# Causal mask of a softmax attention: added by VectorE together with the diagonal block's row maximum, instead of by a product on TensorE

### What does this kernel compute?

```python
q = (x @ w_q).reshape(b, n, 16, 64) / sqrt(64)     # k likewise, v without the scale
dot = jnp.einsum('bqhd,bkhd->bhqk', q, k)
dot = jnp.where(causal, dot, -inf)                  # causal: lower triangle of 1024 x 1024
att = jax.nn.softmax(dot, axis=-1)
out = jnp.einsum('bhqk,bkhd->bqhd', att, v).reshape(b, n, 1024) @ w_u + b_u
```

### Which lines change?

VectorE adds the mask to the diagonal block in PSUM and takes that block's row maximum in the same instruction. A second instruction takes the maximum of the other columns (for i > 0), and a third joins the two and negates. The mask product on TensorE, its two bf16 constants and their casts are gone; the last score product signals that the scores are ready.

```diff
                     for part in (KH, KL):
-                        nc.tensor.matmul(S[h][:, a * P:b * P], Q2[:, u, h, i * P:(i + 1) * P],
+                        last = nc.tensor.matmul(S[h][:, a * P:b * P], Q2[:, u, h, i * P:(i + 1) * P],
                                          part[:, u, h, a * P:b * P], start=part is KH,
-                                         stop=part is KL and b != i + 1)
-                nc.tensor.matmul(S[h][:, i * P:(i + 1) * P], ident_bf[:, :], causal[:, :],
-                                 start=False, stop=True).then_inc(scores_ready, 1)
+                                         stop=part is KL)
+                        if part is KL and b == i + 1:
+                            last.then_inc(scores_ready, 1)
...
-                            nc.vector.tensor_reduce(out=negmax[:, i % 2, h:h + 1], in_=S[h][:, 0:(i + 1) * P],
+                            diag = S[h][:, i * P:(i + 1) * P]
+                            parts = partmax[:, i % 2, h, :]
+                            dve.nop(nofuse=True)
+                            nc.vector.tensor_tensor_reduce(out=diag, in0=diag, in1=causal_f[:, :], scale=1.0,
+                                                           scalar=EMPTY, op0=ALU.add, op1=ALU.max,
+                                                           accum_out=parts[:, 0:1]).then_inc(masked, 1)
+                            if i:
+                                nc.vector.tensor_reduce(out=parts[:, 1:2], in_=S[h][:, 0:i * P],
+                                                        op=ALU.max, axis=AX.X).then_inc(masked, 1)
+                            parts_before = 2 + 4 * (i - 1) + 2 * h if i else h
+                            dve.wait_ge(masked, (2 * j + u) * (4 * BT - 2) + parts_before + (2 if i else 1))
+                            nc.vector.tensor_reduce(out=negmax[:, i % 2, h:h + 1], in_=parts[:, 0:2 if i else 1],
                                                     op=ALU.max, axis=AX.X, negate=True).then_inc(max_ready, 1)
```

More of the change, by code:

```diff
@@ L217, in attention_a @@
         causal_f = sb("causal_f", [P, P])
-        causal = sb("causal", [P, P], BF16)
-        ident_bf = sb("ident_bf", [P, P], BF16)
         wv = sb("wv", [P, PAIRS, P])
@@ L238, in attention_a @@
         negmax = sb("negmax", [P, 2, 2])
+        partmax = sb("partmax", [P, 2, 2, 2])
         rowsum = sb("rowsum", [P, 2, BT, 2])
@@ L252, in attention_a @@
         cst_loaded = sem("cst_loaded")
-        cst_cast = sem("cst_cast")
+        masked = sem("masked")
         z_cleared = sem("z_cleared")
@@ L407, in _ @@
                 pair_fill(kind, half, 0, 0)
-            pe.wait_ge(cst_cast, 2)
             nc.tensor.matmul(O[:, :], OT[:, 0:P], OT[:, 0:GC], start=True, stop=True)
@@ L602, in _ @@
             dve.wait_ge(cst_loaded, 32)
-            nc.vector.tensor_copy(causal[:, :], causal_f[:, :]).then_inc(cst_cast, 1)
-            nc.vector.tensor_copy(ident_bf[:, :], ident[:, :]).then_inc(cst_cast, 1)
             def empty_dve(kind, half, par, j, u):
```

### Where does the old version spend its time?

The page is one execution under the profiler, slowest core; times in us unless marked ns, Lnnn a source line. Parts: engine busy times, 40 slices in busy tenths (PEclk is TensorE's granted clock), DMA queues, the critical chain, the costliest instruction groups (busy, mean ns, idle before and its releaser), DMA issues. The chain is left out here.

```text
span 1916.2 us, 38148 instructions
## 1 busy us (share of the span) xinstructions
PE 1487.7 (78%) x11790; PEld 1114.1 (58%) x11790; DVE 1099.6 (57%) x2200; ACT 874.2 (46%) x1922; POOL 791.3 (41%) x596
## 2 busy tenths in 40 slices
PE   4899999999999999999999999957333157473330
PEld 2677777777777777777777777745111035441110
DVE  5557666766765766676676666669322265682213
ACT  3466666666666666666666666613000012220000
POOL 2534533443453443344345344421456420305654
PEclk7899999999999999999999999977555579585555
DMA  7100000000000000000000000021233500303335
GB/s 238 38 17 15 15 30 15 15 30 15 15 23 22 15 15 30 15 15 30 15 15 16 29 15 15 15 57 38 49 67 56 112 16 1 90 20 56 67 55 143
DMA packets 93693, 74.59 MB, mean 39 GB/s; under 512 B 16160, under 2 KB 86144, under 8 KB 93408
## 3 DMA queue, kind: packets, MB, share of 16 engines
q1 hardware_dynamic: 81088, 63.17, 11.0%
q0 software_dynamic: 12576, 11.08, 4.2%
HBM read 36.21 MB, written 21.23 MB: 30 GB/s over the span
## 5 line engine op out<-in xcount | busy, mean ns | idle before, releaser
L579 ACT ACTIVATE probs<-S,negmax 128x640 f32<-128x640 f32 (+7 forms) x512 | 379.5, 741 | 348.0 <-DVE negmax L666 332.6
L666 DVE TENSOR_REDUCE negmax<-S 128x1 f32<-128x640 f32 (+7 forms) x512 | 385.9, 754 | 262.0 <-PE S L425 256.7
L718 POOL TENSOR_TENSOR KL<-KT,KH 64x1024 fp32r<-64x1024 f32 x132 | 323.9, 2454 | 105.8 <-ACT KH L538 90.6
L442 PE MATMUL TP<-ident,probs 128*128 128x128 f32 x2320 | 355.9, 281 | 8.5 <-ACT PT L555 7.9
L442 PEld LDWEIGHTS TP<-ident,probs 128*128 128x128 f32 x2320 | 257.2, 141 | 157.9 <-issue 143.8
L455 PE MATMUL O<-PT,V 128*64 128x128 f32 x4668 | 313.1, 279 | 0.0
L422 PE MATMUL S<-KH,Q 128*128 128x512 f32 (+3 forms) x768 | 302.2, 393 | 11.0 <-POOL KL L718 11.0
L711 POOL TENSOR_TENSOR Q<-QT,Q 64x1024 fp32r<-64x1024 f32 x66 | 156.6, 2372 | 363.3 <-ACT Q L538 339.5
L643 DVE COPY PT<-TP 128x512 f32<-128x512 f32 (+3 forms) x386 | 203.2, 554 | 151.8 <-PE TP L442 148.4
L455 PEld LDWEIGHTS O<-PT,V 128*64 128x64 f32 x4668 | 250.9, 137 | 20.5 <-issue 5.5
L422 PE MATMUL S<-KL,Q 128*128 128x512 f32 (+3 forms) x768 | 256.2, 346 | 0.0
(11 more groups left out here) (154 smaller groups left out, 2003.7 us busy)
## 6 DMA issues: line engine op xcount, KB each, us to landing
xb<-XT SPq DMA_DIRECT2D x32, 512.0 KB, 3.2
zbuf<-zero_tile SPq DMA_DIRECT2D x16, 528.0 KB, 5.6
w_f<-w_in SPq DMA_DIRECT2D x128, 64.0 KB, 2.2
z_f<-zbuf SPq DMA_DIRECT2D x16, 512.0 KB, 7.2
wqk<-wqk_in SPq DMA_DIRECT2D x32, 128.0 KB, 2.0
table<-xn_f SPq DMA_DIRECT2D x8, 512.0 KB, 4.0
wu<-wu_in SPq DMA_DIRECT2D x33, 64.0 KB, 2.7
X<-x_in SPq DMA_DIRECT2D x4, 512.0 KB, 5.7
```

The source lines that it names most:

```text
L442: last = nc.tensor.transpose(TP[n % 2][:, (k - a) * P:(k - a + 1) * P], probs[:, h, pi % 2, k * P:(k + 1) * P], ident[:, :])
L579: nc.scalar.activation(probs[:, h, i % 2, 0:w], S[h][:, 0:w], ACT.Exp, bias=negmax[:, i % 2, h:h + 1], accum_out=rowsum[:, u, i, h:h + 1]) ...
L666: nc.vector.tensor_reduce(out=negmax[:, i % 2, h:h + 1], in_=S[h][:, 0:(i + 1) * P], op=ALU.max, axis=AX.X, negate=True).then_inc(max_read ...
L718: nc.gpsimd.tensor_tensor(KL[rows, par, h, :], KT[OWN[h], :], KH[OWN[h], par, h, :].bitcast(F32), ALU.subtract).then_inc(k_split, 1)
```

### What were the times without the change?

| what | value |
|---|---|
| median of 3 runs | 1918.67 us (1917.0 to 1919.72) |
| span of the profiled execution | 1916.2 us |
| mask products, first and last start | 54.8 and 1238.6 us |
| busy from 660 to 860 us: PE, DVE, ACT, POOL | 198.70, 135.50, 129.78, 84.92 us |
| granted TensorE clock from 660 to 860 us | 1.00 |
| first score product of head 0 of query block 5, in the pair shown | starts at 707.12 us |

### Did it help?

The edit cost 1.7% of the run time.

The kernel after took 1950.33 us (median; 1949.18 to 1952.19) against 1919.14 us before (median with one more run than in the table above), a ratio of 1.0168 with the interval [1.0154, 1.0183]: 31 us slower. The profiled execution's span is 1948.7 us, and the score products, which before ended with the mask products at 1238.6 us, now go on until 1271.5 us.

What follows compares the result with a forecast made beforehand. TensorE was taken to bound the attention stage, not alone: 1.7 to 2 us stalled against 1.8 saved per pair, 3 us gained to 6 lost over 32 pairs; with delayed exponentials 7 us lost, 1926 us, range 1888 to 1968.

Steps and rivals of the forecast that it cites:

- the side: Whole kernel: slower by over 0.2% at chance 0.52, within 0.2% at 0.12, faster by over 0.2% at 0.36.
- TensorE sets the time there, but not alone: Attention stage: TensorE, busy in 198.7 of every 200 us, sets the time, though not alone.
- What the product gives back: TensorE, attention stage: each removed mask product returns about 0.115 us, 59 us over 512, if nothing else comes to bind.
- What one maximum costs VectorE: VectorE: 0.31 us more busy time plus 0.1 us drain, 0.4 us per maximum, 200 us in all.
- the 0.1 us put down for draining between dependent instructions: VectorE, each three-instruction maximum: an estimated 0.1 us for the drain between dependent instructions, which no row prices.
- Where TensorE stalls: Query blocks 2 to 5: seven longer maxima add 2.8 us, stalling TensorE 1.7 to 2 us per pair of heads.
- the 7 us taken: Whole kernel: net loss of 7 us, from 3 us gained to 6 us lost over 32 pairs, plus a little for exponentials.
- the prediction's own slack: Query blocks 2 to 5: slack and gaps take about 1.1 us of the 2.8 us that longer maxima add.
- VectorE's other work in these blocks: Query blocks 2 to 5: VectorE also carries rescaling, casts and bias sums, so it lacks room there.
- The strongest way to the other side: Maximum costs under 0.3 us extra, mostly in slack; half the TensorE time returns: 1890 us; faster by over 0.2%: 0.36.

### Why was the prediction right about the side and too small in the amount?

**The main cause.** The loss comes from VectorE's longer maximum: with the three-instruction maximum put into the kernel before and the mask product kept, the kernel took 1967.95 us against 1915.17, 53 us more. The product alone, taken out with nothing in its place, gave back 21 us (1893.83 us). The two together, 52.8 - 21.3 = 31.5 us, are the 31.2 us measured for the change. The longer maximum delays the second head's exponential on ScalarE, the eviction of transposes stands behind that exponential in ScalarE's queue, and TensorE waits for the eviction: 62 us in 126 waits in the stage after, 7 us in 32 waits before. That the longer maximum costs the time is shown by its run; the way over the eviction is read from the waits in the traces, and no run moved the eviction.

**TensorE sets the time there, but not alone: right, and more so than was said.** TensorE counted as busy for 198.7 of every 200 us before. Yet cutting VectorE's two sums of the output projection in a pair of heads from 512 columns to one made the kernel before 20 us faster, with no TensorE work removed. A modelled busy share near 100% was no proof that TensorE never waited.

**What the product gives back: mis-sized.** The prediction read steps of 0.16 and 0.07 us behind two mask products and took 0.115 us each, 1.8 us per pair of heads and 59 us in all. A pair has 16 steps from the scores of one query block and head to the next. In the ten where nothing else binds they became 0.84 us shorter together, 0.084 us each, or 1.34 us for 16: 43 us in all for the 59 forecast. Of that even the product's removal alone kept only 0.6 us per pair, since the step from the first head of block 5 grew from 2.63 to 3.00 us, waiting.

**What one maximum costs VectorE: its parts right, its sum too high.** The forecast was 0.4 us more per maximum, 200 us in all. From the start of its first instruction to the end of its last, a maximum took 0.28 us more on average, 145 us in all: 0.25 to 0.27 us in 13 of the 16 places of a pair, 0.37 in two (0.82 to 1.19 us for the first head of block 4). The small joining reduction took 155 ns for the 152 forecast from another instruction, the fused one 295 ns for 286. What was too high is the 0.1 us put down for draining between dependent instructions, which no run shows: the gap before the joining reduction is 0.03 us, and the second reduction mostly starts 0.21 us behind the start of the fused instruction, before that one's 0.295 us are over. The fused instruction's second part in the trace, a read of its accumulator of 132 ns, was not foreseen and lies beside the reduction. VectorE was busy for 68% of the stretch from 660 to 860 us before, where the prediction says about 66%.

**Where TensorE stalls: the step that failed.** The prediction measured the slack from the end of the first head's exponential to the score product that needs its tile (0.5 us) and placed all stalls in query blocks 2 to 5. That path does bind once in a pair, before the scores of block 4: its slack fell from 0.51 to 0.14 us, and TensorE waits 0.2 us there, 6.5 us in all. The path that binds for the most part is another one, from the second head's maximum over its exponential to ScalarE's eviction of the transposes (the 62 us). It also binds outside blocks 2 to 5: the step from the first head of block 0, where the eviction of block 7 is due, grew from 2.20 to 2.63 us, and the one of block 6 from 2.67 to 2.89. A pair lost 1.08 us though the product gave back 1.34, so the stalls make 2.42 us per pair, for 1.7 to 2 us forecast.

**The side came out right with some luck.** The net is 1.08 us lost per pair, for 0.1 us gained to 0.2 us lost: 35 us over the 32 pairs of the trace, for the 7 us taken. The range, 1888 to 1968 us, holds the 1950 us, and slower was the likelier side at 0.52. But three sizes were wrong, and not all to one side: the product's return, the price of a maximum and the stalls. With the measured 0.30 us per maximum in blocks 2 to 5, the prediction's own slack (1.1 us, of which only the 0.5 us is read from a row) and the measured return of the product, its sum would be 7 x 0.30 - 1.1 = 1.0 us stalled against 1.34 us given back, 11 us gained. The too-high price of the maximum stood in for the stalls that were not seen.

**The queue and the loop: the first named, the second missed.** That VectorE's other work in these blocks would make it worse holds for a part: with VectorE's two sums of the output projection cut to one column in both kernels, the change costs 23 us instead of 31, with some 5 us of uncertainty. Not foreseen was that VectorE's longer loop stands still at each return, 3.3 us every second pair. With the loop written out in both kernels the change costs 21 to 23 us. Most of each stop lies in slack: the pair that holds it is only 0.37 us longer. The Trainium skill, in "Runtime: NRT & Kernel Launch", section "Instruction fetch mechanics", says that a taken branch to an instruction outside the small window that an engine holds has to wait for a fetch. The trace agrees: the instruction queue moved 92 packets after, for 16 before, and 43 in the kernel after with VectorE's loop written out, and the stop is at the loop's return alone and gone with the loop. That the stop is this fetch is not shown beyond that.

**The strongest way to the other side** was an extra cost under 0.3 us per maximum that mostly falls into slack, with half of TensorE's time coming back (1890 us). Its first half came true, with 0.28 us on average. Its second did not: the same longer maximum, put in with the mask product kept, lengthened six of a pair's 16 steps, by 0.11 to 0.50 us, and cost the 53 us above.

### What carries over to other kernels?

Moving work off the engine that looks full is worth only what the others let through. So follow one item through every queue behind the new work, each of which is worked off in order, and not only to the instruction that reads its result. Here the costly reader was an eviction that needed nothing of the maximum and merely stood behind the exponential that did. A fused instruction that splits a reduction pays for its parts each time (here 0.28 us on average, to save 0.08 us of TensorE), and a loop body that grows can bring a stop at its return.

### What did the runs show of the hardware beyond that?

VectorE's cast of Q (64x1024, fp32 to fp32r, in SBUF) took 0.69 us the one time that nothing of GpSimd ran beside it, but its median was 1.90 us before and 1.30 us after, though it is the same instruction. It ends 0.55 us behind GpSimd's subtraction, whenever it started. In the kernel before, GpSimd ends at 701.88 + 2.37 = 704.25 and the cast at 704.80:

```profile
701.88 2.37 POOL L711 TENSOR_TENSOR Q<-QT,Q 64x1024 fp32r<-64x1024 f32 x1 [9.77 <-ACT Q L538]
...
702.90 1.90 DVE L296 CAST Q<-QT 64x1024 fp32r<-64x1024 f32 x1
```

In the kernel after, 759.75 and 760.31:

```profile
757.39 2.36 POOL L717 TENSOR_TENSOR Q<-QT,Q 64x1024 fp32r<-64x1024 f32 x1 [8.86 <-ACT Q L535]
...
759.01 1.30 DVE L295 CAST Q<-QT 64x1024 fp32r<-64x1024 f32 x1
```

So the delay of the maxima ahead of this cast was taken back, 0.6 us per pair: the later cast had less of GpSimd's instruction to wait out. It fits with the product taken out alone, where everything moves earlier and the cast took 2.03 us (median), so that the first maximum of block 4 could not follow. The Trainium skill, in "SBUF — State Buffer", section "SBUF: two separate sides", calls the port pair that VectorE and GpSimd share an exclusive lock that the first to start holds for its whole instruction. The trace agrees: 0.55 of the cast's 0.69 us are always left when GpSimd's instruction ends, whether the cast started 0.75 us before that (kernel after), 1.35 us (before) or 1.48 us (product taken out).
